# Attention counts moved to GpSimd and 64-row remainders on both array halves in an audio tower kernel

## The chip, the cores and the metric

The kernel runs on one core of one Trainium2 chip. A core has TensorE (PE, matrix products into the eight banks of PSUM), VectorE (DVE), ScalarE (ACT), GpSimd (POOL) and SyncE (SP), each with its own queue of instructions that it works through in order, tied together by semaphores. The metric is the device time of one launch in microseconds; the median of three runs counts.

## The reference

A small audio tower on 16 clips of 250 frames (C = 192, 12 heads of 16):

```python
h = tokens(x)                                     # frames, DFT, mel, log, DCT, projection
h = h + attn0(layernorm(h))                       # softmax over the 100 largest scores of each row
h = h + ffn0(layernorm(h))                        # 8 experts of width 192, top 2, gate and up
h = h + attn1(layernorm(h))                       # linear attention with relu features
h = h + ffn1(layernorm(h))                        # 16 experts (8 x 128, 8 x 256), top 8, gelu

# attn0, per head
attn = einsum('bhnd,bhmd->bhnm', q, k) * SCALE
kth = top_k(attn, 100)[0][..., -1:]
attn = softmax(where(attn >= kth, attn, -inf))
out = einsum('bhnm,bhmd->bhnd', attn, v)

# ffn0 and ffn1: every expert is computed, a router weights them
gate, up = min(x @ Wg + bg, 7), clip(x @ Wu + bu, -7, 7)
down = ((up + 1) * gate * sigmoid(1.702 * gate)) @ Wd + bd
out = sum_e comb[:, e] * (gelu(x @ w1_e) @ w2_e)
```

All arithmetic is float32.

## The kernel before

The kernel runs five stages one after the other, each over the 16 clips ("batches"): tokens, attention (A), first experts (B), linear attention (C), second experts (D). The instruction order of every engine is written out by hand; a wait is a semaphore count. Loops take two batches an iteration.

**Attention.** A unit is 4 heads of one batch, 8 tiles of 125 rows x 250 scores; there are 48. A period is one step of a pipeline in which units of several ages are worked on: unit 0 is scored, unit 1 gets a first threshold (`a_start`), units 1 to 3 have their scores counted above a threshold, unit 4 is ranked, unit 5 is selected. A count (`a_count`, line 896) is 8 passes on ScalarE that accumulate sign(threshold - score); counts 0 to 2 feed a secant step on VectorE (`a_steps`), which moves three thresholds at once, and count 3 also writes its signs to `mk` as the mask of what lies above. `a_rank` on VectorE makes from count 3 the rank of the wanted score below the threshold, looks for ties (a pass over all 2000 signs, line 1203) and sets `bad` where a row lies outside a window of 16 or has a tie; TensorE sums `bad` over the rows (`a_flag`, line 552), VectorE reads the sum, and one period later `a_full` branches on it: a recount (lines 1239 to 1245), and inside it a full selection. `a_top` does the selection for two tiles a slot, four slots a period: mask out what lies above (line 1271), the 8 largest (1275), take them out (1278), the next 8 (1281), pick the one of the wanted rank (1285), and multiply the exponentials of all scores at or above it (1293) into `p_sb`. TensorE transposes p (`a_pt`, 562), ScalarE copies it out (906), TensorE multiplies with v (`a_pv`, 576). GpSimd only spreads the four heads' q into a padded tile (`a_pad`, 417). In a period, VectorE does the steps, the branch, slots 0 and 1, `a_start`, `a_rank`, slots 2 and 3; every third period it also divides, adds the residual and takes statistics. A dependent small operation on VectorE waits for the one ahead by a semaphore (`top.link`, line 98).

**Experts.** Twelve slots a batch. In a slot TensorE makes two tiles of 128 hidden units x 250 tokens (`m_up`; gate and up in B, two tiles in D) from the normalised tokens, whose 192 channels and a one are laid on two row tiles of 128, so each tile takes two products (`two_k`, line 465, once for each row tile):

```python
ins = two_k(bank[1 + s % 3][:, i * N:(i + 1) * N],
            lambda t: wt[:, t, :], lambda t: xT[:, p, t, :])
```

ScalarE applies the activation, VectorE the router's weight (in B also bias and clip), and two slots later TensorE multiplies the hidden tile back (`m_down`, line 682) into a bank of the batch. The router of the next batch runs in the middle of a batch: TensorE (`route`), VectorE, ScalarE, a transpose, a copy, a DMA to one row, and GpSimd's broadcast of it to all partitions (`spread`, line 439). A float32 product shows in the trace as two records, each with its weight load.

## Time and profile before

| | us |
|---|---|
| median of three runs (2942.63 to 2947.37) | 2945.01 |
| the profiled execution | 2944.47 |
| its span, first to last instruction | 2942.7 |
| tokens and the run-up of attention | 0 to 185 |
| attention, full periods | 185 to 1425 |
| end of attention, change to experts | 1425 to 1500 |
| first experts | 1500 to 2010 |
| linear attention | 2010 to 2320 |
| second experts | 2320 to 2943 |

Over the whole span TensorE is busy 82%, VectorE 64%, ScalarE 52% and GpSimd 9%, but these are averages over stages with different limits, so the stages are read one by one. In a timeline a row gives the start, the busy time, the engine, line and operation, the operands (output, then inputs, partitions x elements), the count of merged instructions, and in brackets how long the engine had stood idle and who released it.

### The profile page before, as it was taken

The numbers are of one execution on the slowest core, as the hardware profiler recorded it, in microseconds if no ns is written. First come the engines' busy times: TensorE is split into PE (matmuls) and PEld (weight loads), VectorE is DVE, ScalarE is ACT, GpSimd is POOL, SyncE is SP. The second block draws the span as 40 slices with busy tenths as digits, with TensorE's granted clock in tenths as the row PEclk, the third lists the DMA queues.
The fourth block names the chain that finished last, engine by engine and source line by source line (L and its number), as shares of the span: only waits on it lengthen the run. The fifth ranks groups of instructions, "written<-read, shape, count | busy, mean of one in ns | idle before, by whom it ended". The sixth has DMA issues, their size and how long they took to land.

```text
span 2942.7 us, 41790 instructions
## 1 busy us (share of the span) xinstructions
PE 2416.3 (82%) x11650; PEld 2107.6 (72%) x11650; DVE 1884.5 (64%) x6920; ACT 1540.3 (52%) x4746; POOL 253.4 (9%) x385
## 2 busy tenths in 40 slices
PE   7567677676767666765679999999999799999999
PEld 3456566565656565655568888887888699999998
DVE  3379899899989899999846666664444232222222
ACT  1689888887888888888422232221111222222222
POOL 0100000000000000000011111110000011111110
PEclk9856666666666667565589999999999799999999
DMA  3000000000000000000010000000000000000000
GB/s 113 1 1 1 1 1 1 1 1 1 1 1 1 1 1 1 1 1 1 1 76 1 0 0 0 0 1 1 0 0 0 1 4 6 6 6 6 6 6 9
DMA packets 6550, 19.09 MB, mean 6 GB/s; under 512 B 1814, under 2 KB 5372, under 8 KB 5628
## 3 DMA queue, kind: packets, MB, share of 16 engines
q1 hardware_dynamic: 3520, 13.85, 1.3%
q10 hardware_dynamic: 2848, 3.46, 0.4%
q14 instruction: 146, 1.20, 0.1%
q8 instruction: 36, 0.59, 0.1%
HBM read 13.85 MB, written 3.07 MB: 6 GB/s over the span
## 4 chain that ended last, share of the span: by engine, by line
PE 42%; DVE 36%; issue 12%; ACT 6%; POOL 2%; DVEq 1%; DMA 1%; ACTq 0%; SPq 0%; POOLq 0%
PE bank L465 21%; PE bank L682 9%; DVE late L1278 4%; DVE late L1271 4%; DVE late L1281 3%; DVE late L1275 3%; DVE late L1132 3%; DVE late L1293 3%; DVE late L1203 3%; ACT late L896 2%; POOL arena L439 2%; PE bank L745 2%; DVE late L1285 2%; PE bank L777 1%; PE bank L765 1%
## 5 line engine op out<-in xcount | busy, mean ns | idle before, releaser
L896 ACT ACTIVATE late<-arena,late 125x250 bf16<-125x250 f32 x1152 | 562.2, 499 | 1.2 <-DVE late L1189 1.2
L576 PEld LDWEIGHTS bank<-vaug,late 125*125 125x125 f32 x1536 | 289.4, 277 | 231.8 <-ACT late L906 223.0
L576 PE MATMUL bank<-vaug,late 125*125 125x17 f32 x1536 | 290.4, 327 | 162.3 <-ACT late L906 162.0
L1420 DVE TENSOR_TENSOR pair<-pair,arena 128x500 f32<-128x500 f32 x192 | 140.4, 732 | 440.0 <-PE bank L682 343.4
L465 PE MATMUL bank<-xT,late 128*128 128x250 f32 x1536 | 360.1, 377 | 0.0
L542 PE MATMUL bank<-late 128*125 128x251 f32 x768 | 329.1, 577 | 23.4 <-POOL late L417 21.5
L993 ACT ACTIVATE pair<-bank 128x500 f32<-128x500 f32 x192 | 112.7, 587 | 382.5 <-PE bank L465 382.3
L562 PE MATMUL bank<-w_ident,late 125*125 125x125 f32 x768 | 197.2, 402 | 131.7 <-DVE late L1293 131.2
L465 PEld LDWEIGHTS bank<-xT,late 128*128 128x128 f32 x1536 | 286.2, 191 | 26.0
L682 PE MATMUL bank<-late,pair 128*125 128x192 f32 x1536 | 280.9, 326 | 0.0
L682 PEld LDWEIGHTS bank<-late,pair 128*125 128x125 f32 x1536 | 258.8, 187 | 9.4 <-DVE pair L1420 0.2
L562 PEld LDWEIGHTS bank<-w_ident,late 125*125 125x125 f32 x768 | 158.2, 286 | 139.3 <-DVE late L1293 139.3
L988 ACT ACTIVATE arena<-bank,w_b_bg 128x250 f32<-128x250 f32 x192 | 90.2, 470 | 313.0 <-PE bank L465 312.8
L542 PEld LDWEIGHTS bank<-late 128*125 128x125 f32 x768 | 210.5, 299 | 58.0 <-POOL late L417 24.5
L896 ACT ACTIVATION_READ_ACCUMULATOR late<-arena,late 125x1 f32 x1152 | 227.6, 198 | 0.0
L1394 DVE SCALAR_TENSOR_TENSOR arena<-arena 128x250 f32<-128x250 f32 x192 | 96.0, 500 | 197.4 <-ACT arena L988 176.5
L465 PE MATMUL bank<-xT,w_b_g 128*128 128x250 f32 x768 | 197.5, 380 | 0.0
L896 ACT ACTIVATE pair<-arena,late 125x250 bf16<-125x250 f32 x384 | 187.6, 492 | 17.3 <-DVE late L1189 17.3
L465 PE MATMUL bank<-xT,w_b_u 128*128 128x250 f32 x768 | 195.1, 376 | 0.0
L914 ACT ACTIVATE late<-arena,late 125x250 f32<-125x250 f32 x384 | 173.4, 506 | 10.0 <-issue 10.0
L1271 DVE SCALAR_TENSOR_TENSOR late<-pair,arena 125x250 f32<-125x250 bf16 x384 | 152.9, 439 | 33.7 <-issue 31.6
L1293 DVE SCALAR_TENSOR_TENSOR late<-arena,late 125x250 f32<-125x250 f32 x384 | 167.4, 478 | 0.3
(169 smaller groups left out, 4185.7 us busy)
## 6 DMA issues: line engine op xcount, KB each, us to landing
late<-in_d SPq DMA_DIRECT2D x1, 3072.0 KB, 10.3
out_h<-osb ACTq DMA_DIRECT2D x16, 187.5 KB
late<-in_d SPq DMA_DIRECT2D x1, 2304.0 KB, 15.3
arena<-in_frames SPq DMA_DIRECT2D x1, 1562.5 KB
w_b_g<-in_b_g SPq DMA_DIRECT2D x1, 1536.0 KB
w_b_u<-in_b_u SPq DMA_DIRECT2D x1, 1536.0 KB
w_b_d<-in_b_d SPq DMA_DIRECT2D x1, 1152.0 KB
w_a_qk<-in_a_qk SPq DMA_DIRECT2D x1, 768.0 KB
```

Source lines behind the costliest of these rows:

```text
L465: ins = pe.matmul(dst, lhs(t), rhs(t), start=t == 0, stop=t == 1)
L542: ins = pe.matmul(bank[2 + s % 2][0:P, half * (N + 1):(half + 1) * (N + 1)], qz[:, qk_slot(u), s, half * P:half * P + P], qk[:, qk_slot(u) ...
L562: ins = pe.transpose(bank[4][0:P, kh * N + half * P:kh * N + half * P + P], p_sb[:, s % 2, half, kh * P:kh * P + P], ident[0:P, 0:P])
L576: ins = pe.matmul(bank[5][0:P, at:at + VW], pT[:, s % 2, kh, half * P:half * P + P], vaug[:, p, kh, UH * g + s, :], start=kh == 0, stop=kh ...
L682: ins = pe.matmul(D[0:P, half * C:(half + 1) * C], hid[:, s % 2, i, half * P:half * P + P], wd, start=(m == 1 and s == 0 and i == 0 and ha ...
L896: ins = sc.activation(mk[:, n_par(u), t, :] if k == 3 else junk[:, t, :], s_sb[:, ub, t, 0:N], ACT.Sign, bias=thr[:, (n_par(u) + k + 1) % ...
L914: ins = sc.activation(e_sb[:, s, half, :], s_sb[:, ub, t, 0:N], ACT.Exp, bias=nmx[:, ub, t:t + 1], scale=float(DH) ** -0.5)
L993: sc.activation(gl[:, s % 2, :, :].rearrange("p i n -> p (i n)"), bank[1 + s % 3][:, 0:2 * N], ACT.Gelu_apprx_tanh).then_inc(gelu_set, 1)
L1271: top.mark(dv.scalar_tensor_tensor(work[:, half, :], mk[:, m, t, :], BIG, s_sb[:, ub, t, 0:N], ALU.mult, ALU.min))
L1278: top.mark(dv.match_replace(work[:, half, :], m16[:, half, 0:8], work[:, half, :], -BIG))
L1293: ins = dv.scalar_tensor_tensor(p_sb[:, s % 2, half, :], s_sb[:, ub, t, 0:N], kth[:, s % 2, half:half + 1], e_sb[:, s, half, :], ALU.is_ge ...
L1420: dv.tensor_tensor(hid[:, s % 2, :, :], gl[:, s % 2, :, :], c, ALU.mult).then_inc(hid_set[1], 1)
```

## The change

Attention. Count 3 leaves ScalarE. GpSimd makes the mask with 8 comparisons (1 where the score is at or above the threshold) and adds its two halves (`a_above`); VectorE reduces the half sums to the number above. Ties need no test any more, so the tie pass and the recount go, and what is left behind the branch is the full selection. VectorE's small operations of `a_steps`, `a_start` and `a_rank` are cut into pieces that `a_top` issues between its own wide operations: the steps in slot 0, the start in slot 1, the rank in slot 2. The branch now precedes the steps. The two masks of a slot become one operation. The flag product of TensorE moves from slot 2 to the end of slot 3, its read by VectorE from slot 2 to behind slot 3.

Experts. Of the second row tile only 64 rows are loaded. The weights of these rows stand twice as often: for even slots on partitions 0 to 63, for odd slots on 64 to 127 (`b_rem`, `d_rem`), and GpSimd copies the tokens' rows to the upper half (`upper`, tile xU). TensorE takes slots in pairs: four products over the whole first row tile, then four over 64 rows, alternating between the halves of the array, each half into its own bank; then two `m_down`. Four banks take the place of three. In B VectorE finishes a slot's hidden tile in the slot itself. The transpose of the next batch's tokens moves from slot 1 to the first pair.

```diff
+            def a_above(u):
...
+                carry()
+                for t in range(UT):
+                    ins = pool.tensor_scalar(mk[:, m, t, :], s_sb[:, ub, t, 0:N],
+                                             thr[:, (m + 4) % 2, 3, t:t + 1], None, ALU.is_ge)
+                ins.then_inc(mk_set, 1)
+                pool.wait_ge(mk_set, n + 1)
+                ge(pool, bad_set, n)
+                pool.tensor_tensor(halfsum, mk[:, m, :, 0:N // 2], mk[:, m, :, N // 2:N],
+                                   ALU.add).then_inc(halfsum_set, 1)
+
             def a_period(b, g, p):
+                if unit(b, g, p, 4):
+                    a_above(unit(b, g, p, 4))
                 if unit(b, g, p, -1):
                     a_pad(unit(b, g, p, -1))
...
+            def upper(m, b, p):
+
+                pool.wait_ge(xt_set[MO[m]["ph"]], b + 1)
+                ge(pool, up_ps[m], 12 * (b - 1))
...
+                pool.tensor_copy(xU[64:128, p, :], xT[0:64, p, 1, :]).then_inc(xu_set[m], 1)
...
-                    if s == 2 and unit(b, g, p, 4):
-                        a_flag(3 * b + g - 4)
...
+                    if s == 3 and unit(b, g, p, 4):
+                        a_flag(3 * b + g - 4)
...
-                for i, wt in enumerate(tiles):
-                    ins = two_k(bank[1 + s % 3][:, i * N:(i + 1) * N],
-                                lambda t: wt[:, t, :], lambda t: xT[:, p, t, :])
-                ins.then_inc(up_ps[m], 1)
+                for slot in (s, s + 1):
+                    for i in (0, 1):
+                        at = 128 * slot if m == 0 else 128 * (2 * slot + i)
+                        pe.matmul(bank[UP[slot % 4]][:, i * N:(i + 1) * N], whole[i][:, at:at + 128], xT[:, p, 0, :],
+                                  start=i == 0, stop=False, skip_group_check=True)
+                if s == 0:
+                    pe.wait_ge(xu_set[m], b + 1)
+                for i in (0, 1):
+                    for o in (0, 1):
+                        rows = slice(64 * o, 64 * o + 64)
+                        x = xT[rows, p, 1, :] if o == 0 else xU[rows, p, :]
+                        ins = pe.matmul(bank[UP[(s + o) % 4]][:, i * N:(i + 1) * N],
+                                        rest[rows, s // 2, 128 * i:128 * i + 128],
+                                        x, start=False, stop=True, skip_group_check=True)
+                        if i == 1:
+                            ins.then_inc(up_ps[m], 1)
...
-                    for s in range(12):
+                    for s in range(0, 12, 2):
                         m_up(m, b, p, s)
-                        if s >= 2:
-                            m_down(m, b, p, s - 2)
-                        elif not first:
-                            m_down(m, b - 1, 1 - p, 10 + s)
+                        for was in (s - 2, s - 1):
+                            if was >= 0:
+                                m_down(m, b, p, was)
+                            elif not first:
+                                m_down(m, b - 1, 1 - p, 12 + was)
                         if not last:
-                            if s == 1:
+                            if s == 0:
                                 x_transpose(ph, b + 1, 1 - p)
...
-                    if s == 0 and unit(b, g, p, 4):
-                        a_count(unit(b, g, p, 4), 3)
...
+                def number():
+                    dv.wait_ge(halfsum_set, n + 1)
+                    carry(6)
+                    short.mark(dv.tensor_reduce(above, halfsum, AX.X, ALU.add))
...
+                top.mark(dv.scalar_tensor_tensor(work, mk[:, m, 2 * s:2 * s + 2, :], -BIG,
+                                                 s_sb[:, ub, 2 * s:2 * s + 2, 0:N], ALU.mult, ALU.add))
+                after_mask()
+                top.wait()
...
+                if old:
                     a_full(old)
...
+                sides()
+                a_top(old, 0, (move, spans, ratios, widths, stepped))
+                if g == 2 and has(b - 2):
+                    divide(0, b - 2, bank[5], pv_ps, 12 * (b - 1))
+                a_top(old, 1, start)
+                a_top(old, 2, rank_of)
+                if g == 0 and has(b + 1):
+                    normalise(0, b + 1, 1 - p)
+                a_top(old, 3, idle)
+                if last:
+                    a_flag(last)
+                if g == 2 and has(b - 2):
+                    residual(1, b - 2, bank[7], proj_ps[0], b - 1, h_set["A"])
...
-            def m0_slot(new, was):
...
+            def m0_slot(b, p, s):
...
+                dv.wait_ge(u_set, n + 1)
+                dv.wait_ge(gc_set, n + 1)
+                ge(dv, down_ps[0], n - 1)
+                dv.scalar_tensor_tensor(hid[:, s % 2, 0, :], up[:, s % 2, :], 1.0 - LIMIT,
+                                        gc[:, s % 2, :], ALU.max, ALU.mult).then_inc(hid_set[0], 1)
```

VectorE in an attention period, before: the rank (`rank`, `tiny` and the mask lie in `late` and `pair`) and the slot behind it.

```order
L1065 MEMSET carrier 1x1
L78 ISA
L1203 TENSOR_SCALAR late<-pair 125x2000
L1205 TENSOR_SCALAR late<-late 125x8
L1209 TENSOR_SCALAR late<-late 125x8
L1210 TENSOR_TENSOR late<-late 125x8
L1211 TENSOR_REDUCE late<-late 125x1
L1214 SCALAR_TENSOR_TENSOR late<-late 125x1
L1216 TENSOR_SCALAR late<-late 125x1
L1218 SCALAR_TENSOR_TENSOR late<-late 125x1
L78 ISA
L1271 SCALAR_TENSOR_TENSOR late<-pair,arena 125x250 x2
```

The same place after, slot 2 with the rank's pieces between its operations:

```order
L1362 SCALAR_TENSOR_TENSOR late<-pair,arena 125x500
L1294 REGISTER_ALU
L1134 MEMSET carrier 1x1
L1296 TENSOR_REDUCE late<-late 125x8
L1367 MAX late<-late 125x8 x2
L1300 TENSOR_SCALAR late<-late 125x8
L1301 TENSOR_SCALAR late<-late 125x8
L1371 MATCH_REPLACE late<-late 125x250 x2
L1305 TENSOR_TENSOR late<-late 125x8
L1375 MAX late<-late 125x8 x2
L1309 TENSOR_REDUCE late<-late 125x1
L1380 SCALAR_TENSOR_TENSOR late<-w_iota,late 125x16 x2
```

The seven small operations that followed each other are five, and each has a wide one ahead of it.

TensorE in attention, before: the flag product (L552) stands ahead of the scores (L542) of slot 2.

```order
L562 MATMUL bank<-w_ident,late 125x125 x4
L549 REGISTER_ALU
L552 MATMUL bank<-ones_col,late 1x1
L98 REGISTER_ALU
L542 MATMUL bank<-late 125x251 x2
```

After, it (L614) stands behind slot 3's product with v (L638), which waits for ScalarE's copy:

```order
L624 MATMUL bank<-w_ident,late 125x125 x4
L98 REGISTER_ALU
L604 MATMUL bank<-late 125x251 x2
L638 MATMUL bank<-vaug,late 125x17 x4
L611 REGISTER_ALU
L614 MATMUL bank<-ones_col,late 1x1
```

The flag is now queued behind that product.

TensorE in the first experts, before: two slots, gate and up (each x2 are the two row tiles), then down.

```order
L465 MATMUL bank<-xT,w_b_g 128x250 x2
L465 MATMUL bank<-xT,w_b_u 128x250 x2
L682 MATMUL bank<-w_b_d,pair 125x192 x2
L465 MATMUL bank<-xT,w_b_g 128x250 x2
L465 MATMUL bank<-xT,w_b_u 128x250 x2
L682 MATMUL bank<-w_b_d,pair 125x192 x2
```

After, a pair:

```order
L728 MATMUL bank<-xT,w_b_g 128x250
L728 MATMUL bank<-xT,w_b_u 128x250
L728 MATMUL bank<-xT,w_b_g 128x250
L728 MATMUL bank<-xT,w_b_u 128x250
L736 MATMUL bank<-xT,w_b_rem 128x250
L736 MATMUL bank<-xU,w_b_rem 128x250
L736 MATMUL bank<-xT,w_b_rem 128x250
L736 MATMUL bank<-xU,w_b_rem 128x250
L758 MATMUL bank<-w_b_d,pair 125x192 x4
```

The count of products is the same; half of those over the tokens now use one half of the rows (xT the lower, xU the upper).

## Rows read from the trace of the kernel before

**Rows 1.** Stages: start:end, length, busy us (instructions) per engine, granted clock, DMA

```profile
185.00:1425.00 1240.00, 867.70 (x3604) 742.62 (x3605) 1143.00 (x4701) 1054.38 (x3723) 84.80 (x205) 0.65 0.00 1
1500.00:2010.00 510.00, 494.01 (x2564) 441.68 (x2563) 310.44 (x924) 146.61 (x267) 77.79 (x93) 1.00 0.00 1
2320.00:2943.00 623.00, 600.86 (x3275) 560.66 (x3273) 177.88 (x433) 168.66 (x267) 70.17 (x31) 0.99 0.02 6
```

**Rows 2.** Timeline of VectorE in one attention period

```profile
823.95 0.06 DVE L1065 MEMSET carrier<- 1x1 f32 x1 [1.21 <-ACT late L896]
...
824.42 0.19 DVE L1177 COPY_PREDICATED late<-side,late 125x24 f32<-125x24 int32 x1
824.52 0.18 DVE L1178 COPY_PREDICATED late<-side,late 125x24 f32<-125x24 int32 x1
...
826.39 0.75 DVE L1271 SCALAR_TENSOR_TENSOR late<-pair,arena 125x250 f32<-125x250 bf16 x2 [0.48 <-issue]
...
835.26 2.23 DVE L1132 TENSOR_REDUCE late<-arena 125x8 f32<-125x2000 f32 x1
...
838.56 2.24 DVE L1203 TENSOR_SCALAR_CACHE_REDUCE late<-pair 125x2000 bf16<-125x2000 bf16 x1
...
842.02 0.75 DVE L1271 SCALAR_TENSOR_TENSOR late<-pair,arena 125x250 f32<-125x250 bf16 x2
...
845.90 0.14 DVE L1225 CAST badi<-bank 1x1 int32<-1x1 f32 x1
```

**Rows 3.** The first step operation of a period: count, ns min/median/max, first and last start

```profile
L1173 DVE TENSOR_SCALAR side<-late x50: 171/178/180, 109.1 to 1425.4; 125x24 int32<-125x24 f32 x50
```

**Rows 4.** The recount behind the branch, same columns

```profile
L1239 DVE TENSOR_SCALAR pair<-arena,late x32: 343/346/353, 294.6 to 1273.4; 125x250 bf16<-125x250 f32 x32
```

**Rows 5.** Timeline of ScalarE in the same period (8 L896 passes follow 833.38)

```profile
833.38 0.89 ACT L914 ACTIVATE late<-arena,late 125x250 f32<-125x250 f32 x2
...
838.07 0.56 ACT L906 COPY late<-bank 125x500 f32<-125x500 f32 x1
838.52 0.57 ACT L873 COPY arena<-bank 125x502 f32<-125x502 f32 x1
...
845.03 0.38 ACT L855 COPY late<-bank 128x250 f32<-128x250 f32 x1
```

**Rows 6.** Timeline of TensorE: the flag product and a product with v

```profile
842.12 0.19 PE L552 MATMUL bank<-ones_col,late 125*1 125x1 f32 x2 [1.49 <-DVE late L1218]
...
855.92 1.05 PE L576 MATMUL bank<-vaug,late 125*125 125x17 f32 x8 [1.89 <-ACT late L906]
```

**Rows 7.** GpSimd's copies, and a VectorE pass beside them: columns as rows 3

```profile
L417 POOL COPY late<-late x192: 382/393/657, 85.8 to 1323.4; 32x250 f32<-32x250 f32 x192
...
L445 POOL COPY arena<-arena x32: 1006/1011/1292, 1504.2 to 1974.5; 64x1000 f32<-64x1000 f32 x32
...
L1394 DVE SCALAR_TENSOR_TENSOR arena<-arena x192: 400/420/1340, 1495.9 to 2001.4; 128x250 f32<-128x250 f32 x192
```

**Rows 8.** Timeline of TensorE in the two expert stages

```profile
1707.78 0.81 PE L682 MATMUL bank<-w_b_d,pair 128*125 128x192 f32 x4
1708.43 1.01 PE L465 MATMUL bank<-xT,w_b_g 128*128 128x250 f32 x4
...
1710.12 0.81 PE L682 MATMUL bank<-w_b_d,pair 128*125 128x192 f32 x4
...
2615.84 0.38 PE L648 MATMUL bank<-w_ident,comb 125*16 125x125 f32 x2
2616.06 1.86 PE L465 MATMUL bank<-xT,late 128*128 128x250 f32 x8
...
2623.73 1.46 PE L682 MATMUL bank<-late,pair 128*125 128x192 f32 x8
2625.03 1.85 PE L465 MATMUL bank<-xT,late 128*128 128x250 f32 x8
```

**Rows 9.** Timeline of GpSimd in the second experts: the broadcast

```profile
2631.94 4.20 POOL L439 PARTITION_BROADCAST arena<-arena  x1 [5.92 <-issue]
```

More of the change, by code:

```diff
@@ L229, in build @@
         T_LO, Y_LO, T_HI, Y_HI = range(4)
-        signs = own([P, 4, UT], late)
+        signs = own([P, 3, UT], late)
         miss, width, span, inverse = (own([P, 3 * UT], late) for _ in range(4))
-        ties = own([P, 1], late)
-        tied = own([P, UT * N // 2], late).bitcast(mybir.dt.bfloat16)
-        tiny = own([P, 4, UT], late)
+        above = own([P, UT], late)
+        halfsum = own([P, UT * N // 4], late).bitcast(mybir.dt.bfloat16).rearrange("p (t n) -> p t n", t=UT)
+        way = own([P, UT], late)
+        off = own([P, 3, UT], late)
+        picked = own([P, 2, 16], late)
         rank = own([P, 2, UT], late)
@@ new lines, in move, with spans @@
+                def move():
+                    short.wait()
+                    for i, (tt, yy) in enumerate(((T_LO, Y_LO), (T_HI, Y_HI))):
+                        short.mark(dv.copy_predicated(end[tt], side[:, i, :], t))
+                        short.mark(dv.copy_predicated(end[yy], side[:, i, :], miss))
+                def spans():
+                    short.wait()
+                    short.mark(dv.tensor_tensor(span, end[Y_LO], end[Y_HI], ALU.subtract))
+                    short.mark(dv.tensor_tensor(width, end[T_HI], end[T_LO], ALU.subtract))
@@ L1266, in a_top, with nothing @@
+                    full.start()
+                    full.link(dv.memset(rank[:, m, :], 0.0))
+            def nothing():
+                pass
+            def a_top(u, s, beside):
+                after_mask, after_max, after_replace, after_max2, after_pick = beside
+                if not u:
+                    for piece in beside:
+                        piece()
+                    return
                 n, ub = u[3:]
                 m = n_par(u)
-                top.start()
+                top.mark(dv.scalar_tensor_tensor(work, mk[:, m, 2 * s:2 * s + 2, :], -BIG,
+                                                 s_sb[:, ub, 2 * s:2 * s + 2, 0:N], ALU.mult, ALU.add))
+                after_mask()
+                top.wait()
@@ L1269, in a_top @@
                 for half in (0, 1):
[L1270 to L1274 removed]
                     top.mark(dv.max(m16[:, half, 0:8], work[:, half, :]))
+                after_max()
                 for half in (0, 1):
```

326 lines of the change are left out of this document (162 added, 164 removed).

## The prediction

> **What bounds the kernel now.** I read the stages first [rows 1]. In attention (185 to 1425 us) VectorE is busy 1143 of 1240 us and ScalarE 1054, while TensorE stands at a granted clock of 0.65 with time to spare. In the two expert stages (1500 to 2010 and 2320 to 2943 us) TensorE is busy 494 of 510 and 601 of 623 us at the full clock (1.00 and 0.99, the 2.4 GHz level), and nobody else is above 61%. So the two halves of the change touch two different bounds and can be summed.
>
> Next comes one attention period on VectorE [rows 2]. Every period works on one unit (4 heads, 8 tiles of 125x250). The reader is to see where 25 us go: from the first carrier write at 823.95 to the first mask at 826.39 stand the threshold steps and the flag read, 2.44 us; a slot (mask, max, replace, max, pick, product, each for two tiles) takes 845.90 - 842.02 = 3.88; the start of a unit 838.56 - 835.26 = 3.30, of which 2.23 is one wide reduction; the rank 842.02 - 838.56 = 3.46, of which 2.24 is one wide pass; the flag 0.07. Sum 2.44 + 4 x 3.88 + 3.30 + 3.46 + 0.07 = 24.79. To this comes a wait for ScalarE's counts, 1.21 here, some 0.28 in the mean over periods. VectorE hardly idles; it loses time in chains of tiny dependent operations. Independent ones start 0.10 apart (824.42 and 824.52) though each takes 0.18; in the rank seven small ones take 842.02 - 838.56 - 2.24 = 1.22, some 0.2 apiece since each waits for the last. There are 50 such periods, 109.1 to 1425.4 [rows 3].
>
> **Attention, part by part.** (1) ScalarE's fourth count (8 sign passes) goes. A count costs 838.07 - 833.38 = 4.69 less 0.79 for the two exponentials ahead, 3.90 us [rows 5]. ScalarE was second to VectorE, so its own time is only room. (2) The tie count, a pass over 2000 elements (2.24), becomes a reduction over 1000 half sums; wide passes cost 1.04 ns an element plus 0.16 (2000 in 2.24, 250 in 0.42 [rows 2, 7]), so some 1.15. The rank's five small operations go between wide ones, where they cost 0.1 each: 3.46 becomes about 1.65, 1.8 saved. (3) Start: 2.23 + 7 small ones without waits, 2.9, saves 0.4. (4) Steps and flag: 15 small operations without their waits, 2.44 becomes 2.07, saves 0.4. (5) Two masks become one of 500 elements, worth 0.05 a slot, which a slot with nothing to put between gives back: 0 to 0.2, I take 0.1. VectorE's own work falls by 2.7, to 22.1 us a period, and the 0.28 wait goes in its old form.
>
> (6) What is late next. The steps now end after slot 0's picks instead of ahead of the slot: 2.07 + about 3.0 of the 3.88 = 5.05 us into the period, and both ScalarE's counts and GpSimd wait for them. ScalarE's queue behind that wait: count 3.90, copies 0.45 and 0.47 [rows 5], exponentials and count 4.69, the same two copies 0.92, the q and k copies 0.6, exponentials and count 4.69: 15.7. Then it copies the third slot's transposes (0.58), TensorE multiplies them with v (1.05), and only behind that, since the flag product moves to the end of the period in TensorE's order, comes the flag (0.19) that VectorE awaits [rows 6]. With 0.3 for signals and 0.3 for the flag's way there and back: 5.05 + 0.3 + 15.7 + 0.58 + 1.05 + 0.19 + 0.3 = 23.2, and 0.45 more in the mean for the extra copies of two periods in three: 23.6. This loop is longer than VectorE's 22.1, so VectorE will idle ahead of the flag read. The division and the normalisation (1.6 us in three periods, 0.5 a period) fall into that idle time, the residual does not. Gain a period: 24.79 + 0.28 - 23.6 = 1.4, plus 0.5, about 1.9; I take 2.0, since the flag read varies by some tenths. Over 46 full periods 92 us.
>
> (7) GpSimd's count must not be later than slot 2's mask, at 2.07 + 3.88 + 3.88 + 2.9 + 0.6 = 13.3 us. It starts at about 5.4 with a carrier (0.2 to 0.8). A comparison of 250 elements is bounded below by the 32x250 copy, 0.39, and above by some 0.6 for a second operand; I take 0.45, so 8 cost 3.1 to 4.8. The half sum reads 2 x 1000 elements: between one copy of 1000 (1.01) and two of them (2.0), and I take 2.0 as the two inputs are what it reads [rows 7]. Ready at 10 to 13.2: just in time. The Trainium skill (GPSIMD Engine Reference, section 3.1) puts a two-input operation at about 2.6 cycles an element, here an estimate of 2.2 us; no row here shows one that wide, and by it the count would still be ready by 13.4.
>
> (8) GpSimd and VectorE collide: a two-input VectorE pass of 0.42 median took up to 1.34 us in the stage where GpSimd runs 1.01 us copies [rows 7], so one can hold the other off for a whole instruction. GpSimd's busy time grows from 2 to about 8 us a period. I put VectorE's loss at 0.5 to 1.5 a period; the slack of loop (6), 1.5 us, hides it. If that cover were gone it would cost 23 to 69 us.
>
> (9) The recount of a unit with ties goes: 32 passes of L1239, 8 a time, so four units [rows 4]. Each is 8 x 0.35, a 2.2 us reduction and small ones, about 5 us: 20 us. The remaining fallback asks the same window as before, and no unit fell outside it. Attention: 92 + 20 = 112 us.
>
> **Expert stages.** A pair of slots in before is 2 x 1.69 of up products (1708.43 to 1710.12) and the down products, 0.65 a slot in the first stage (1707.78 to 1708.43) and 1.30 in the second (2623.73 to 2625.03) [rows 8]. An up product is eight records of 0.211 us a slot, half of them on the second row tile, of which the change uses 64 rows. It then puts two slots' remainders on opposite halves of the array: per pair 8 whole records (1.69) and 8 half ones. If a half record may start while the other half still works, in order, the sequence low, low, high, high, low, low, high, high of 0.211 each needs 5 units, not 8: 1.06 instead of 1.69, 0.63 saved. Perfect pairing gives 4 units (0.84 saved), no overlap 8 (nothing). No row of before shows two half-array products, so both ends stay; I take 5, which is what order without overtaking allows. 6 pairs x 16 batches x 0.63 = 60 us a stage.
>
> Cover: hidden tiles are due later than they come. In the second stage a pair leaves 2.60 + 2.75 us between a slot's up product and its down product, against 0.6 (ScalarE) and 0.7 each (VectorE). In the first the pair leaves 1.30 + 2.75 against some 3.2 for two slots, and the transpose of the next batch moves up to the first pair while its normalisation still follows slot 0 on VectorE: a wait of about 1.2 us a batch, which takes the place of waits of the same size there now. I take 5 us off: 55 and 60. The copy of the remainder rows to the upper partitions stands on GpSimd ahead of the broadcast and behind nothing that is due; it also brings GpSimd's switch back from the broadcast forward, whose other switch is the 5.92 us idle ahead of the broadcast [rows 9], so that chain gets shorter, not longer. The loads carry fewer bytes in more pieces and end under the token stage and attention: nothing.
>
> **Sum.** The profiled execution took 2944.47 us (span 2942.7, 1.8 around it), 0.5 under the median of 2945.01, so its sum stands for the median: 2944.5 - 112 - 55 - 60 = 2717.
>
> **Rivals.** *The halves do not overlap.* Nothing in the trace shows that they do; for it speaks only that the records are in order and touch different rows and banks. Then only attention gains: 2944.5 - 112 = 2832. *GpSimd is late.* With comparisons of 0.9 and a half sum of 2.6 the count is ready at 15.9, VectorE stands 2.6 in slot 2, and the 92 us go: 2944.5 - 20 - 115 = 2810. For it: GpSimd's spans are rough and it also loses the collisions; against it: 2 us of work lie between its price and the due time at my values. Both together: 2925. *Slower: the switch between whole and half array empties it.* Place: two switches a pair, 12 a batch, 384 in all. Price: at worst the whole way of a lone product, 0.19 [rows 6], and as much for a fresh load, 0.38 us: 146 us. Without overlap this decides from 112 / 384 = 0.29 us on, and at 0.38 gives 2944.5 - 112 + 146 = 2978; with overlap 0.38 would give 2863. Against it: the 16-column transposes that stand between whole products take 2616.06 - 2615.84 = 0.22, two records' worth, with no gap on either side [rows 8]. The Trainium skill says the contrary (TensorEngine Tiling (Array Packing), Key Properties): a change of tiling mode drains the engine. By that rule this rival or the 2863 would come true; the transposes above do not agree with a dear switch, but they narrow columns, not rows, so no row here settles it.
>
> **How the numbers follow.** Forecast 0.53, its own range 2645 (perfect pairing, 40 us more, and loop (6) shorter by 0.7 us a period, 32) to 2775. No overlap 0.19, GpSimd late 0.12, both 0.08, slower 0.08. The range of 8 in 10 takes in the forecast and the first two rivals with 28 us on top: 2645 to 2860. A measurement here can tell about 0.2% (6 us) from no change. Faster: 0.53 + 0.19 + 0.12 + 0.05 = 0.89; same 0.03, from the case of both; slower 0.08.
>
> **What would show it.** In the changed profile: periods about 2 us shorter, VectorE idle ahead of the flag read, ScalarE idle ahead of its first count, no fourth count; half sums ready ahead of slot 2; half-array records starting under 0.2 us apart in the mean; expert batches shorter by 3.5 to 4 us. Wrong it is if a wait for the half sum stands in each period, if half records start 0.21 apart throughout, or if a gap stands ahead of each group of them.

## The result, and the profile after

| | us |
|---|---|
| before, median | 2946.19 (2942.63 to 2949.59) |
| after, median | 2836.82 (2835.78 to 2839.18) |
| ratio | 0.963, 95% interval 0.9613 to 0.9647 |
| predicted | 2717, range 2645 to 2860 |

The change saves 109 us where 227 were forecast. The profiled execution of the changed kernel has a span of 2834.0 us (2942.7 before). The first router product of each expert stage and the first product with the q and k weights of the linear attention cut both spans into stages:

| stage | before | after | gain | forecast |
|---|---|---|---|---|
| tokens and attention | 1477.5 | 1452.7 | 24.8 | 112 |
| first experts | 531.3 | 497.0 | 34.3 | 55 |
| linear attention | 303.6 | 304.3 | -0.7 | 0 |
| second experts | 630.3 | 580.0 | 50.3 | 60 |

So 87 of the 118 missing us are missing in attention. The stage windows of the changed kernel, with the columns of [rows 1] (the third window ends with its span):

```profile
185.00:1425.00 1240.00, 808.79 (x3640) 710.74 (x3640) 1056.55 (x4418) 893.44 (x3010) 534.21 (x665) 0.69 0.00 1
1500.00:2010.00 510.00, 478.90 (x2750) 386.43 (x2748) 316.94 (x936) 142.24 (x282) 83.04 (x115) 0.99 0.00 1
2320.00:2834.00 514.00, 508.28 (x2997) 433.03 (x2995) 195.13 (x392) 143.32 (x241) 68.86 (x54) 1.00 0.02 7
```

In attention VectorE is busy 1057 of 1240 us, 86 fewer than in [rows 1], but attention ends only 24.8 us sooner: most of what was work has become waiting. GpSimd went from 85 to 534 us. The waits of VectorE between 200 and 1140 us, which is 34 periods (us in all, times, longest):

```profile
DVE late L1296 <- issue: 52.6, 23, 2.8
DVE carrier L1134 <- issue: 50.7, 40, 3.4
DVE badi L1322 <- PE bank L614: 28.4, 23, 2.7
```

L1296 is the reduction of the half sums, which waits for GpSimd (the profile names no releaser; the two timelines below show that it starts as the half sum ends). L1322 is the read of the flag. L1134 is the carrier write behind the register load and the branch: 0.6 to 1.0 in an ordinary period, 2.2 to 3.4 where the loop over batches turns. Before the change VectorE stood 38.7 us around its branch and the turn of the loop in the same window, so only 12 us of this are new. One period, VectorE and then GpSimd:

```profile
922.62 0.17 DVE L1282 TENSOR_TENSOR late<-late 125x24 f32<-125x24 f32 x1
...
930.17 0.67 DVE L1362 SCALAR_TENSOR_TENSOR late<-pair,arena 125x500 f32<-125x500 bf16 x1
933.60 1.19 DVE L1296 TENSOR_REDUCE late<-late 125x8 f32<-125x1000 bf16 x1 [2.77 <-issue]
```

```profile
923.09 0.18 POOL L448 TENSOR_TENSOR carrier<-carrier 1x1 f32<-1x1 f32 x1 [12.49 <-DVE late L1282]
923.25 8.36 POOL L461 TENSOR_SCALAR pair<-arena,late 125x250 bf16<-125x250 f32 x8
931.69 1.87 POOL L466 TENSOR_TENSOR late<-pair 125x1000 bf16<-125x1000 bf16 x1
```

The period's first carrier write is at 918.06. The last step (L1282) ends 4.7 us later, GpSimd starts at once, and its half sum is ready 15.5 us into the period. VectorE could have taken it at 930.83, 12.8 us in, and stands 2.77. The comparisons are what is long: 8 take 8.36 us. Over the whole run (count, ns min/median/max, first and last start):

```profile
L461 POOL TENSOR_SCALAR pair<-arena,late x384: 896/899/1614, 139.9 to 1409.7; 125x250 bf16<-125x250 f32 x192
L466 POOL TENSOR_TENSOR late<-pair x48: 1864/2005/2066, 147.1 to 1410.7; 125x1000 bf16<-125x1000 bf16 x48
```

A comparison takes 0.90 us, not 0.45, and the half sum 2.0, as taken.

In the second experts TensorE shows the halves side by side (timeline of one pair: down products, 8 whole records, 8 half ones, down products):

```profile
2583.71 1.85 PE L728 MATMUL bank<-xT,late 128*128 128x250 f32 x8
2585.49 0.47 PE L736 MATMUL bank<-xT,late 64*128 64x250 f32 x1
2585.50 0.47 PE L736 MATMUL bank<-xU,late 64*128 64x250 f32 x1
2585.81 0.37 PE L736 MATMUL bank<-xT,late 64*128 64x250 f32 x1
2585.82 0.37 PE L736 MATMUL bank<-xU,late 64*128 64x250 f32 x1
...
2586.23 0.37 PE L736 MATMUL bank<-xT,late 64*128 64x250 f32 x1
2586.24 0.37 PE L736 MATMUL bank<-xU,late 64*128 64x250 f32 x1
2586.54 2.87 PE L758 MATMUL bank<-late,pair 128*125 128x192 f32 x16
```

A record on the lower half (xT) and one on the upper half (xU) start 0.01 us apart, four times. The steps between these twins are 0.32, 0.21 and 0.21, and 0.30 pass until the down products. The pair takes 2586.54 - 2581.01 = 5.53 us (its down products began at 2581.01) against 5.98 of before.

### The profile page after: what moved, and what is told of

Read it like the earlier page. It is cut to its first block and busy times, and to the rows that moved or that the text cites. A ratio compares the mean times of both kernels' runs of the same rounds, so it can differ in the third digit from the quotient of the medians.

```text
span 2834.0 us, 41038 instructions
## 1 busy us (share of the span) xinstructions
PE 2251.7 (79%) x11650; PEld 1893.4 (67%) x11650; DVE 1809.2 (64%) x6540; ACT 1347.3 (48%) x3978; POOL 742.2 (26%) x929
## 5 line engine op out<-in xcount | busy, mean ns | idle before, releaser
L1511 DVE TENSOR_TENSOR pair<-pair,arena 128x500 f32<-128x500 f32 x192 | 172.7, 905 | 354.8 <-PE bank L758 297.8
L461 POOL TENSOR_SCALAR pair<-arena,late 125x250 bf16<-125x250 f32 x384 | 370.1, 978 | 0.0
L638 PEld LDWEIGHTS bank<-vaug,late 125*125 125x125 f32 x1536 | 265.1, 251 | 99.4 <-ACT late L977 85.1
L604 PE MATMUL bank<-late 128*125 128x251 f32 x768 | 296.5, 529 | 21.5 <-POOL late L441 18.1
L638 PE MATMUL bank<-vaug,late 125*125 125x17 f32 x1536 | 253.6, 302 | 58.1 <-ACT late L977 58.0
L1389 DVE SCALAR_TENSOR_TENSOR late<-arena,late 125x250 f32<-125x250 f32 x384 | 199.3, 559 | 0.0
L728 PE MATMUL bank<-xT,late 128*128 128x250 f32 x768 | 181.7, 380 | 0.0
L977 ACT COPY late<-bank 125x500 f32<-125x500 f32 x192 | 108.8, 566 | 131.8 <-PE bank L624 131.8
L950 ACT COPY arena<-bank 125x502 f32<-125x502 f32 x192 | 110.1, 575 | 107.3 <-PE bank L604 102.7
L758 PE MATMUL bank<-w_b_d,pair 128*125 128x192 f32 x768 | 152.9, 339 | 9.7 <-DVE pair L1499 9.7
```

The source lines that it names most:

```text
L461: ins = pool.tensor_scalar(mk[:, m, t, :], s_sb[:, ub, t, 0:N], thr[:, (m + 4) % 2, 3, t:t + 1], None, ALU.is_ge)
L604: ins = pe.matmul(bank[2 + s % 2][0:P, half * (N + 1):(half + 1) * (N + 1)], qz[:, qk_slot(u), s, half * P:half * P + P], qk[:, qk_slot(u) ...
L638: ins = pe.matmul(bank[5][0:P, at:at + VW], pT[:, s % 2, kh, half * P:half * P + P], vaug[:, p, kh, UH * g + s, :], start=kh == 0, stop=kh ...
L728: pe.matmul(bank[UP[slot % 4]][:, i * N:(i + 1) * N], whole[i][:, at:at + 128], xT[:, p, 0, :], start=i == 0, stop=False, skip_group_check ...
L758: ins = pe.matmul(D[0:P, half * C:(half + 1) * C], hid[:, s % 2, i, half * P:half * P + P], wd, start=(m == 1 and s == 0 and i == 0 and ha ...
L1389: ins = dv.scalar_tensor_tensor(p_sb[:, s % 2, half, :], s_sb[:, ub, t, 0:N], kth[:, s % 2, half:half + 1], e_sb[:, s, half, :], ALU.is_ge ...
```

## Experiments

Three groups: what holds attention, what a GpSimd instruction costs by itself, and what the half array gives and costs. "End of attention" is the first router product of the first experts in each kernel. Most of these kernels ran once. The five whose attention is the changed kernel's end it between 1447.0 and 1452.7 us, so differences of less than 6 us there say nothing.

### Late ranks: nobody waits for the half sums

```diff
-        halfsum = own([P, UT * N // 4], late)...
+        halfsums = own([P, UT * N // 2], late)...
-                    dv.wait_ge(halfsum_set, n + 1)
+                    ge(dv, halfsum_set, n)            # the last unit waits for its own
-                    short.mark(dv.tensor_reduce(above, halfsum, AX.X, ALU.add))
+                    short.mark(dv.tensor_reduce(above, halfsums[:, 1 - m, :, :], AX.X, ALU.add))
...
+                if s == 0:                            # the mask of the unit that is selected
+                    dv.wait_ge(mk_set, n + 1)
...
```

> The changed kernel with two half-sum buffers: GpSimd and VectorE do all of their work, but the rank in slot 2 reads the half sums of the unit before, so that nobody waits for the comparisons of this period (the ranks are those of the wrong unit and the window test is switched off). Theory, GpSimd is late: in the changed kernel VectorE stands 52.6 us in 34 periods ahead of the reduction of the half sums, 1.55 a period; without that 48 x 1.55 = 74 us go, 2837 - 74 = 2763. Rival, the wait only covers the next one (the loop over ScalarE's three counts, pv and the flag) or the collisions with GpSimd: VectorE then stands at the flag instead, and the time stays above 2815.

Measured: 2796.96 us; attention ends at 1413.5, 39.2 sooner, half of the 74 that the wait was reckoned at. In its place VectorE waits at the flag, 42.7 us in 35 periods where it was 28.4 in 34 (16 us more over the whole stage), and its own passes take some 20 us longer (busy 1119 us from the third period to the end of attention, 1098 in the changed kernel):

```profile
DVE badi L1324 <- PE bank L616: 42.7, 30, 2.5
```

So GpSimd is late, and behind it stand the loop that the prediction named and more collisions.

### No count: neither wait nor collision

```diff
-                for t in range(UT):
-                    ins = pool.tensor_scalar(mk[:, m, t, :], s_sb[:, ub, t, 0:N], ...)
-                ...
-                pool.tensor_tensor(halfsum, mk[:, m, :, 0:N // 2], mk[:, m, :, N // 2:N],
+                pool.tensor_tensor(carrier[0:1, 3:4], carrier[0:1, 2:3], carrier[0:1, 2:3],
                                    ALU.add).then_inc(halfsum_set, 1)
```

> The changed kernel without GpSimd's comparisons and half sum (left out; the mask and the half sums are constants, each row keeps its 8 largest): neither wait nor collision. Theory, GpSimd is late and collisions come on top: the wait 74 us as in the run with late ranks, and what VectorE's passes lose beside GpSimd (the final product 559 against 478 ns, 384 of them, 31 us; the masks and the small ones another 15): 2837 - 74 - 46 = 2717. The prediction's loop of 23.6 us a period as the next bound would stop it some 87 us below the changed kernel, at 2750. Rival, GpSimd is not the cause: within 15 us of 2837.

Measured: 2754.75 us; attention ends at 1371.5, 106.0 ahead of the kernel before. That is where the loop was to stop it, 2750, and not the 2717 of wait and collisions alone. VectorE waits at the flag alone:

```profile
DVE badi L1319 <- PE bank L611: 59.0, 37, 2.6
```

The ordinary periods, read from the starts of the first step operation, are 24.2, 24.2 and 24.4 us long (forecast 23.6; before 26.1 to 26.8). The wait is 1.6 a period, the slack that the prediction worked out as 1.5.

### The early flag, on three kernels

```diff
                     if g == 2 and s == 3 and has(b - 2):
                         a_proj(b - 2)
+                    if s == 3 and unit(b, g, p, 4):
+                        a_flag(3 * b + g - 4)
...
-                    if s == 3 and unit(b, g, p, 4):
-                        a_flag(3 * b + g - 4)
```

On the changed kernel itself:

> The changed kernel with one edit: TensorE takes the flag product right behind the third slot's transposes, ahead of the fourth slot's scores and of the product with v. In the changed kernel VectorE waits 28.4 us in 34 periods for the flag, 0.84 each. Theory, the loop over ScalarE's counts, pv and the flag holds VectorE beside the late half sums: 47 x 0.84 = 39 us go, 2798. Rival, the wait only moves to the half sums or to ScalarE's counts: above 2825.

On the kernel with late ranks:

> The kernel with late ranks (nobody waits for this period's half sums; ranks of the wrong unit, window test off) and the early flag product: neither of the two waits, all of the collisions. The flag wait there is 42.7 us in 35 periods, 57 in 47: 2797 - 57 = 2740 if nothing else is due next.

On the kernel without the count:

> The kernel without GpSimd's count (left out: constant mask and half sums) and with the early flag product: neither wait nor collision, VectorE's own work is what is left. Its flag wait is 59.0 us in 37 periods, 75 in 47: 2755 - 75 = 2680. Against the run with late ranks and the early flag the difference is then the collisions alone: 42 us if it is the same as between the two kernels with the late flag, 60 where the flag wait hid a part.

Measured: 2792.41, 2739.65 and 2679.93 us, each within 6 us of the theory. Attention ends at 1406.6, 1354.5 and 1296.2. The wait for the flag is gone from the first two and 1.0 us in all in the third; in the first the wait for the half sums stays as it was:

```profile
DVE late L1296 <- issue: 54.4, 24, 2.8
```

Without count and flag wait the shortest periods take 22.1 us, the prediction's figure for VectorE's own work; the other ordinary ones take 22.7 and 23.3. The last two kernels differ by the collisions alone: 1354.5 - 1296.2 = 58.3 us of attention, 1.2 a period, and all of it is work (VectorE is busy 1114.9 of the last 1197.9 us of the one, 1057.2 of 1138.4 of the other). Where they lie is seen in the same groups of both (count, busy us, mean ns, idle before), first of the kernel with late ranks, then of the one without the count (the MAX8 rows read one tile):

```profile
L1393 DVE SCALAR_TENSOR_TENSOR late<-arena,late 125x250 f32<-125x250 f32 x384 | 204.5, 573 | 0.0
L1302 DVE TENSOR_SCALAR late<-late 125x8 f32<-125x8 f32 x48 | 18.3, 381 | 0.0
L1379 DVE MAX8 late<-late 125x8 f32<-125x250 f32 x384 | 140.3, 405 | 0.0
```

```profile
L1386 DVE SCALAR_TENSOR_TENSOR late<-arena,late 125x250 f32<-125x250 f32 x384 | 180.2, 511 | 0.0
L1297 DVE TENSOR_SCALAR late<-late 125x8 f32<-125x8 f32 x48 | 7.3, 152 | 0.0
L1372 DVE MAX8 late<-late 125x8 f32<-125x250 f32 x384 | 140.8, 408 | 0.0
```

The final products lose 24 us. L1302, a tiny operation that falls beside the half sum, takes 0.38 us where its twin without a count (L1297) takes 0.15, 11 us in 48. Three small operations with two inputs lose 15 more, the masks 7. MAX8 loses nothing. The Trainium skill (SBUF — State Buffer, Who interferes with whom) says which: a VectorE pass with two inputs in SBUF contends with a GpSimd instruction that reads, one with a single input outside the two-port modes does not, and a tensor_scalar may use those modes. The trace agrees: 573 against 511 ns, 405 against 408, 381 against 152.

### No half sum

```diff
-                pool.tensor_tensor(halfsum, mk[:, m, :, 0:N // 2], mk[:, m, :, N // 2:N],
-                                   ALU.add).then_inc(halfsum_set, 1)
-                    dv.wait_ge(halfsum_set, n + 1)
+                    dv.wait_ge(mk_set, n + 1)
-                    short.mark(dv.tensor_reduce(above, halfsum, AX.X, ALU.add))
+                    short.mark(dv.tensor_reduce(above, mk[:, m, :, :], AX.X, ALU.add))
```

> The changed kernel without the half sum on GpSimd: VectorE reduces the 2000 mask values itself (some 2.24 us instead of 1.19), and waits for the comparisons only. Theory, GpSimd is late: the count is ready 1.9 us earlier, most of the 1.55 us wait goes, 1.05 more work comes: a gain of 0.3 to 0.5 a period, 15 to 25 us, so about 2817. Rival, collisions with the half sum are what counts (final products of up to 2.08 us): 50 us or more, 2785. If neither counts: 1.05 x 48 = 50 us slower, 2887.

Measured: 2796.61 us, 0.9481 of before (0.9465 to 0.9497), 40 us better than the change and between theory and rival. The wait for the count is gone, the reduction takes 2.23 instead of 1.19, and the final products fall from a mean of 564 to 491 ns between 200 and 1140 us, with none above 0.85 us where the changed kernel has some of 2.08: so the wait and the collisions both count. The flag wait stays, 34.4 us in 35 periods.

### The price of a GpSimd instruction by itself

```diff
+                for r in range(3):
+                    done(pool.tensor_scalar(bf(dst)[:, 0:250], src[:, 0:250], ptr, None, ALU.is_ge))
+                    done(pool.tensor_scalar(dst[:, 0:250], src[:, 0:250], ptr, None, ALU.is_ge))
+                    done(pool.tensor_scalar(bf(dst)[:, 0:250], src[:, 0:250], 0.25, None, ALU.is_ge))
+                    ...
+                    done(pool.tensor_tensor(dst[:, 0:250], src[:, 0:250], src[:, 250:500], ALU.add))
+                    ...
```

> The changed kernel with 36 GpSimd instructions alone in the stage between the expert stages, where nothing else of GpSimd runs: comparisons of 250 elements with a pointer or a number, fp32 or bf16 in and out, a product, two copies, a sum of two tensors of 250, and comparisons, a difference and a half sum of 900. Theory, the price of a comparison is its own: some 0.88 us for 125x250 fp32 to bf16 with a pointer, as in attention (median 0.90). Rival, collisions with VectorE make it dear: 0.45 to 0.6 here. The time of the whole kernel stays within 10 us of 2837, as this stage waits for GpSimd nowhere, or the second expert stage starts later by up to 25 us.

Measured: 2836.42 us, and in the first and second of the three rounds (timeline of GpSimd, which does nothing else in the linear attention stage):

```profile
1948.23 0.91 POOL L525 TENSOR_SCALAR pair<-pair 125x250 bf16<-125x250 bf16 x1
...
1961.23 0.91 POOL L522 TENSOR_SCALAR pair<-pair 125x250 bf16<-125x250 f32 x1
1962.23 0.91 POOL L523 TENSOR_SCALAR pair<-pair 125x250 f32<-125x250 f32 x1
1963.22 0.83 POOL L524 TENSOR_SCALAR pair<-pair 125x250 bf16<-125x250 f32 x1
...
1965.14 0.85 POOL L526 TENSOR_SCALAR pair<-pair 125x250 f32<-125x250 f32 x1
1966.06 0.39 POOL L527 COPY pair<-pair 125x250 f32<-125x250 f32 x1
...
1967.00 0.63 POOL L529 TENSOR_TENSOR pair<-pair 125x250 f32<-125x250 f32 x1
1967.72 2.54 POOL L530 TENSOR_SCALAR pair<-pair 125x900 bf16<-125x900 f32 x1
```

The comparison costs 0.91 here too, 0.91 to 0.93 in the three rounds. VectorE does nothing from 1947.8 to 1959.4 and from 1965.7 to 1972.4, so L525 (bf16 in and out) and the wide L530 have nothing beside them: the price is the comparison's own, not the collisions'. Type, pointer or number (0.83) and operation (a product, L526, 0.85) hardly matter; 900 elements cost 2.54. What matters is the form: a copy of 250 takes 0.39, a sum of two tensors 0.63, an operation with a scalar more than either.

### Both remainders on one half, and on the whole array

```diff
-                        rows = slice(64 * o, 64 * o + 64)
-                        x = xT[rows, p, 1, :] if o == 0 else xU[rows, p, :]
+                        rows = slice(0, 64)          # the second kernel: slice(0, 128)
+                        x = xT[rows, p, 1, :]
```

> The changed kernel with the remainders of both slots of a pair on rows 0 to 63 (the second slot then multiplies the first one's rows and weights, so its sum is wrong): as many half-array products and switches, no overlap. If the halves overlap to 5 units of 0.211 us out of 8, as the prediction takes it: 192 pairs x 0.63 = 121 us more, 2958. If they overlap to 4 units: 162 more, 2999. If they do not overlap in the changed kernel: 2837.

> The changed kernel with the remainders of both slots as products over all 128 rows (the upper 64 multiply the wrong rows, so the sums are wrong): the order by pairs stays, no half-array product, no switch, no overlap. Theory, each switch between whole and half array costs: in the changed kernel a pair of the second expert stage takes 5.53 us, 0.40 more than its records at 0.211 with four remainders side by side (1.69 + 0.84 + 2.60). Against the run with both remainders on one half, 2987, this one is then 192 x 0.40 = 77 us shorter, 2910. Rival, half products are slow in themselves or the pair order costs: as long as that run, 2987.

Measured: 2987.02 and 2943.96 us, 43 apart where 77 were expected. The second experts have few waits and are read without them: 660.6 us with both remainders on one half, 622.9 with whole ones, 580.0 in the changed kernel, 630.3 before. One pair in each (one half first, then whole):

```profile
2575.09 1.95 PE L736 MATMUL bank<-xT,late 64*128 64x250 f32 x8
2576.97 2.87 PE L758 MATMUL bank<-late,pair 128*125 128x192 f32 x16
2579.68 1.85 PE L728 MATMUL bank<-xT,late 128*128 128x250 f32 x8
2581.46 1.95 PE L736 MATMUL bank<-xT,late 64*128 64x250 f32 x8
```

```profile
2576.90 2.76 PE L758 MATMUL bank<-late,pair 128*125 128x192 f32 x16
2579.50 1.85 PE L728 MATMUL bank<-xT,late 128*128 128x250 f32 x8
2581.19 1.85 PE L736 MATMUL bank<-xT,late 128*128 128x250 f32 x8
2582.88 2.76 PE L758 MATMUL bank<-late,pair 128*125 128x192 f32 x16
```

From half group to half group a pair takes 6.37 us, with whole products (down group to down group) 5.98. So the two switches of a pair cost 0.39, and 37.7 us in this stage's 96 pairs. The overlap brings 660.6 - 580.0 = 80.6, 0.84 a pair: four records out of eight, a perfect pairing. The order by pairs itself, with whole products, saves 630.3 - 622.9 = 7.4. In the first experts the two stages differ by 4.7 only (569.2 and 564.5), though a pair away from the waits pays the same there: 5.06 us from half group to half group (1702.75 to 1707.81) with both remainders on one half, 4.68 (1704.17 to 1708.85) with whole ones. Two things hide it. TensorE is idle 54.0 us in that stage with whole remainders and 38.0 with half ones, most of it for the normalised tokens. And behind such waits its granted clock falls to the lower level, 1.2 GHz, for some 3.4 us at a time (0.50 from 1748 to 1751, behind 2.03 us of idle time), though not behind every one: eight times with whole remainders, once with half ones, some 11 us of lost work. About 6 us stay open.

### The order of the remainder products

```diff
-                for i in (0, 1):
-                    for o in (0, 1):
+                for o in (0, 1):
+                    for i in (0, 1):
```

> The changed kernel with the remainder products in the order low, low, low, low, high, high, high, high (records; both halves of one slot's remainder, then the other slot's). If a record may not overtake an earlier one that waits, as the prediction assumed, only one pair overlaps: 7 units of 0.211 instead of the 5 of the prediction or the 4 that the changed kernel shows, 81 to 121 us more, 2918 to 2958. If each half of the array has a queue of its own that is at least four records deep: 2837.

Measured: 2836.44 us, the changed kernel's time. Four records for the lower half stand ahead of those for the upper half in the program, and in the trace the two halves still start together:

```profile
2585.57 0.47 PE L736 MATMUL bank<-xT,late 64*128 64x250 f32 x1
2585.59 0.47 PE L736 MATMUL bank<-xU,late 64*128 64x250 f32 x1
```

Each half takes its records as if from a queue of its own, at least four deep; "in order without overtaking" does not hold.

### Three waits mended

```diff
 (no half sum, and the early flag, as above)
+                    if m == 0 and not last:
+                        normalise(ph, b + 1, 1 - p)
                     for s in range(12):
...
-                            if s == 0:
+                            if s == 0 and m == 1:
                                 normalise(ph, b + 1, 1 - p)
```

> The changed kernel with three edits: no half sum on GpSimd (VectorE reduces the 2000 mask values), the flag product of TensorE ahead of the scores and the product with v of the fourth slot instead of behind them, and in the first expert stage the normalisation of the next batch ahead of slot 0 on VectorE instead of behind it. Theory, these are the waits that stand: 2797 for the first, 34.4 us of waiting for the flag in 35 periods times 47, 46 us, of which the next wait gives back a third, and 16 x 1.1 of waiting for the normalised tokens: 2797 - 31 - 18 = 2748. Rival, the flag comes no earlier or the wait returns at ScalarE's counts: 2779.

Measured: 2728.27 us, 0.9258 of before (0.9242 to 0.9273), 20 us better than the theory, which had taken a third of the flag wait as given back; none was. Attention ends at 1365.7 (111.8 ahead of before), the first experts take 475.7 (55.6 less). That these are the prediction's 112 and 55 is chance: this kernel has other terms, with the reduction of 2000 on VectorE and the flag early. TensorE's waits in steady batches of that stage, of the changed kernel (1480 to 1900) and of this one (1400 to 1840):

```profile
PE bank L534 <- DVE xn L1155: 15.2, 14, 1.1
PE bank L758 <- DVE pair L1499: 8.5, 14, 0.7
```

```profile
PE bank L753 <- DVE pair L1494: 9.1, 16, 0.7
```

### Four slots to a group

```diff
+                for slot in range(s, s + 4):
+                    ge(pe, gelu_set, 12 * b + slot - 3)
+                    ... two whole products into bank[UP[slot % 4]]
+                for pr in (s, s + 2):
+                    ... the half products of this pair
-                ge(dv, down_ps[1], 12 * b + s - 1)
+                ge(dv, down_ps[1], 12 * b + s - 3)
```

> The kernel with the three mended waits, and in the second expert stage four slots to a group instead of two: 16 whole products, then 16 half ones, then the down products of four slots (two more hidden tiles hold them). Half as many switches between whole and half array, the same products. Theory, a pair pays 0.39 us for its switches (37.7 us between the run with both remainders on one half, 660.6 in this stage, and the one with whole remainders, 622.9): 48 pairs' worth of switches go, 19 us, 2709. Rival, the price is the half products' own (a slower first record): no change, 2728; or ScalarE and VectorE are late for groups of four: slower.

Measured: 2705.71 us, 0.9183 of before (0.9167 to 0.9198), the best here. The second experts take 561.2 instead of 581.0: 19.8 us, 0.41 for each of the 48 pairs' worth of switches that went. One group:

```profile
2506.27 3.62 PE L748 MATMUL bank<-xT,late 128*128 128x250 f32 x16
2509.82 0.47 PE L757 MATMUL bank<-xT,late 64*128 64x250 f32 x1
2509.83 0.47 PE L757 MATMUL bank<-xU,late 64*128 64x250 f32 x1
...
2511.71 2.87 PE L779 MATMUL bank<-late,pair 128*125 128x192 f32 x16
```

Sixteen half records take 2511.71 - 2509.82 = 1.89, eight units of 0.211 and the same 0.2 at the ends as eight did. So the price hangs on the switch, not on the half products.

## Why the prediction was wrong, point by point

The direction was right, and the time lies in the range, but the likeliest case was the wrong one: the rival "GpSimd is late" came true (0.12), with experts 30 us short of the forecast. That rival gave 2810 with a count ready at 15.9 us and a stand of 2.6; measured are 15.5 and 2.77, and 2810 + 21 + 10 = 2841 for the shortfalls of the two expert stages, against 2836.82. That this is so near is in part luck: the rival let a wait of 2.6 in every period take the 92 us alone and held the collisions at nothing; measured, the wait is 1.55 in the mean and brings 39 when it goes, and the collisions bring 42.

**Steps (1) to (6) and (9)** hold in what they save. Without GpSimd's part attention gains 106.0 where 112 were forecast. The loop over three counts, pv and flag gives 24.2 (23.6 forecast) and is the next bound, with VectorE idle ahead of the flag. The sums themselves are short on both sides: the ordinary period before takes 26.1 and more where 25.07 were summed, so the gain of 1.9 in the ordinary period (2.0 taken) came out of two errors that nearly cancel. The recounts are gone: among periods of the same place in the batch none is 5 us longer.

**Step (7) failed, and is the cause.** It bounded a comparison by the 0.39 of a copy and 0.6 "for a second operand". The probe gives 0.91, outside the bounds: a copy is no lower neighbour of an operation with a scalar, and no row showed one. Eight cost 7.3 instead of 3.6, in place 7.8. The half sum was right at 2.0; by the Trainium skill (GPSIMD Engine Reference, section 3.1) the estimate was 2.2, and the trace agrees roughly. (By it the count was 0.1 us late already, 13.4 against 13.3.) "Just in time" with 0.1 to 3.3 us in hand became 2.7 us late in the period shown; VectorE stands for it in 23 of 34 periods, 1.55 in the mean of all. Taking the wait away brings 39.2 us with the late flag, 1406.6 - 1354.5 = 52.1 without it.

**Step (8)** had the size right (1.2 a period, in its 0.5 to 1.5) and the cover wrong. Between the run with late ranks and the one without the count VectorE's busy time in attention differs by 56 us, and 42.0 of them reach the end (1413.5 - 1371.5), not nothing. With the count but no wait for it the ordinary periods stay at 24.2, as without the count: there the loop's slack does hide the collisions. But the third period of a batch, with division and residual, takes 28.9 instead of 26.5 to 28.0, and the one at the edge of the loop over batches 34.5 instead of 31.5. VectorE still waits 1.6 to 2.5 us for the flag there, so it is not short of slack: the collision lengthens the loop itself. One third period of the run with late ranks (a row each of VectorE, GpSimd and ScalarE):

```profile
558.40 2.46 DVE L1393 SCALAR_TENSOR_TENSOR late<-arena,late 125x250 f32<-125x250 f32 x2
558.59 2.01 POOL L468 TENSOR_TENSOR late<-pair 125x1000 bf16<-125x1000 bf16 x1
562.16 0.57 ACT L979 COPY late<-bank 125x500 f32<-125x500 f32 x1 [1.30 <-PE bank L626]
```

The division puts the final products of slot 1 beside the half sum. The second one starts 0.2 us after the half sum, takes 2.08 us instead of 0.48 and ends 0.3 behind it. So TensorE transposes that slot late, and ScalarE stands 1.30 for the transposes and 1.10 for the scores behind them, in the chain of counts that leads to the flag. ScalarE stands 1.8 to 2.5 us in this place in each of the eleven third periods looked at (230 to 1130 us) and not at all in ordinary ones; without the count it is at most 0.4. There are 14 such products of 2.08 us: 14 x 2.4 = 34 of the 42, an estimate.

The account of attention is 106.0 - 42.0 - 39.2 = 24.8, in this order; with the early flag the collisions are 58.3 and the wait 52.1.

**Second experts.** Forecast 60, measured 50.3. The eight half records take four units, since order does not hold them, and not five (0.84 a pair, not 0.63). But the switches, which stood in the sum at nothing and in the rival at up to 0.38 each, cost 0.39 for the two of a pair. Together 0.45, 43 us; 7.4 come from the order by pairs. The Trainium skill (TensorEngine Tiling (Array Packing), Key Properties) says that a change of tiling mode drains the engine; the trace agrees that each switch has a price, about 0.2 us, a unit of 0.211. Beside an overlap of 0.84 a pair that is too little to make the change slower.

**First experts.** Forecast 55, measured 34.3. TensorE's busy time falls by 49.8 (502.7 to 452.9), about what the second experts gain, and its idle time rises by 15.5 (28.6 to 44.1). So the cover was mis-sized: the wait for the next batch's normalised tokens (1.1 a batch) was taken to replace waits of the same size, with 5 us off. In steady batches of before TensorE waits once, 1.2 us, for them; its 6.6 us of waits are for hidden tiles, and these stay. With the normalisation ahead of slot 0 the idle time is 23.1 and the stage gives 55.6.

## What to carry to other kernels

Before work moves to an idle engine, find a row of the same form of instruction on that engine. Where there is none, a row of another form is no bound (here a copy of 0.39 stood for a comparison of 0.91), and the forecast should say what the kernel costs if the work comes later than it is due. A wait that goes shows the next one, so take the waits of a loop away together: here the end of attention moves by 39 and by 46 us one by one, by 98 with both. Cover is to be read for each kind of period, not for the mean one, and an engine that waits is no cover when the collision sits in the chain that it waits for.

## What the runs showed of the hardware that was not expected

A GpSimd operation with a scalar costs 0.91 us for 125x250 and 2.54 for 125x900, more than a sum or a difference of two tensors of the same size (0.63 and 2.09 in the probe), in every type tried. A VectorE product with two inputs that started 0.2 us after a GpSimd sum of two tensors took 2.08 us instead of 0.48 and ended just behind it, 14 times out of 14. The two halves of the array work fully side by side whichever order their products are given in, up to four records ahead. Going to half products and back costs 0.39 us, whether 8 or 16 records stand between.
